# A reciprocal root for four layer norms: ACT's square root and one Newton step, or a guess from the bits and three Newton steps on DVE

## What was changed

The root of 1 / (variance + epsilon) is no longer taken by ACT. DVE shifts the bits of the number right by one, subtracts that from a constant, reads the result as a float, and makes three Newton steps on it. The two semaphores between DVE and ACT go, and so does ACT's part, `norm_root`, at its four places.

```diff
+ROOT_BITS = 0x5F3759DF
...
-mv_ready rstd_ready const_ready step_dve stored
+const_ready step_dve stored
...
                 step(v.tensor_scalar(veps[:, b, :], mv[:, b, :, 1], EPS, None, ALU.add))
-                v.reciprocal(rinv[:, b, :], veps[:, b, :]).then_inc(S["mv_ready"], 1)
+                bits = root[:, b, :].bitcast(I32)
+                step(v.tensor_scalar(bits, veps[:, b, :].bitcast(I32), 1, None, ALU.arith_shift_right))
+                step(v.tensor_scalar(bits, bits, -1, ROOT_BITS, ALU.mult, ALU.add))
...
             def norm_newton(b, layer):
-                dve.wait_ge(S["rstd_ready"], B * layer + b + 1)
-                step(v.tensor_tensor(rinv[:, b, :], root[:, b, :], root[:, b, :], ALU.mult))
-                step(v.tensor_tensor(rinv[:, b, :], rinv[:, b, :], veps[:, b, :], ALU.mult))
-                step(v.tensor_scalar(rinv[:, b, :], rinv[:, b, :], -0.5, 1.5, ALU.mult, ALU.add))
-                step(v.tensor_tensor(rstd[:, b, :], rinv[:, b, :], root[:, b, :], ALU.mult))
+                for last in (False, False, True):
+                    step(v.scalar_tensor_tensor(out=rinv[:, b, :], in0=root[:, b, :], scalar=-0.5, in1=root[:, b, :],
+                                                op0=ALU.mult, op1=ALU.mult))
+                    step(v.tensor_tensor(rinv[:, b, :], rinv[:, b, :], veps[:, b, :], ALU.mult))
+                    step(v.scalar_tensor_tensor(out=(rinv if last else root)[:, b, :], in0=rinv[:, b, :],
+                                                scalar=0.5 if last else 1.5, in1=root[:, b, :], op0=ALU.add, op1=ALU.mult))
+                step(v.tensor_tensor(rstd[:, b, :], rinv[:, b, :], root[:, b, :], ALU.add))
...
-            def norm_root(b, layer):
-                act.wait_ge(S["mv_ready"], B * layer + b + 1)
-                f(root[:, b, :], rinv[:, b, :], ACT.Sqrt).then_inc(S["rstd_ready"], 1)
```

More of the change, by code:

```diff
@@ L1669, in _ @@
                     adapter_relu(0, 7, 0, P, bdn)
-                if (g, u) == (5, 9):
-                    norm_root(0, 0)
                 if (g, u) == (6, 11):
@@ L1685, in _ @@
             silu(0, 4, 5, 6, 7)
-            norm_root(1, 0)
             copy_norm(1, 5, 0)
@@ L1798, in _ @@
                     adapter_relu(0, 7, 1, AD, ab1)
-                if tick == 97:
-                    norm_root(0, 1)
                 if tick == 104:
@@ L1811, in _ @@
             gelu(0, 3, 4)
-            norm_root(1, 1)
             copy_norm(1, 7, 1)
```

## The computation

```python
x = x + _L0_attn_ref(_L0_cond_ref(x, ...), ...)
x = x + _L0_ffn_ref(_L0_cond2_ref(x, ...), ...)
x = x + _L1_attn_ref(_L1_cond_ref(x, ...), ...)
x = x + _L1_ffn_ref(_L1_cond2_ref(x, ...), ...)

def _L0_cond2_ref(hidden, profile_ids, down_w, down_b, up_w, up_b, ln_g, ln_b):
    ...
    z = jax.nn.relu(jnp.einsum('bsh,bhk->bsk', hidden, Wd) + bd)
    y = hidden + jnp.einsum('bsk,bkh->bsh', z, Wu) + bu
    mu = jnp.mean(y, axis=-1, keepdims=True)
    var = jnp.mean(jnp.square(y - mu), axis=-1, keepdims=True)
    return (y - mu) * jax.lax.rsqrt(var + EPS) * g + b

def _L1_cond2_ref(...):        # the same shape of work, bottleneck of 32
    ...
    normed = (x - mean) * jax.lax.rsqrt(var + LN_EPS)
    return normed * gamma[language_ids][:, None, :] + beta[language_ids][:, None, :]
```

## The kernel as it stood

| what | us |
|---|---|
| median of 3 runs (lowest, highest) | 476.39 (474.88, 478.92) |
| the profiled execution's own time | 478.41 |
| its span | 476.4 |
| PE busy | 425.3 (89%) |
| DVE busy | 294.0 (62%) |
| ACT busy | 233.5 (49%) |
| POOL busy | 111.4 (23%) |
| chain that ended last, by engine | PE 58%, DVE 14%, ACT 6% |

### One profiled run, no edit

How to read it: one execution, slowest core, us unless ns; L and a number is a source line. 1 busy time by engine, 2 the same in 40 slices (tenths; PEclk the granted TensorE clock), 3 DMA queues, 4 the chain that set the end, 5 groups by cost and what they waited for, 6 DMA issues and landing times.

```text
span 476.4 us, 7864 instructions
## 1 busy us (share of the span) xinstructions
PE 425.3 (89%) x2811; PEld 264.6 (56%) x2811; DVE 294.0 (62%) x666; ACT 233.5 (49%) x446; POOL 111.4 (23%) x137
## 2 busy tenths in 40 slices
PE   7979989999888988988798887999999998888896
PEld 5666222233232573374454455999799876752544
DVE  2989988786933454846778641665367445754572
ACT  1410767675777635726666444453553355432340
POOL 7201111111110110001543220664257233311000
PEclk9979999999999999999899788999999999888999
DMA  6381268300011000372165002000000000000000
GB/s 180 125 197 67 53 140 176 67 2 1 3 29 35 0 1 1 115 191 56 56 172 136 5 20 60 0 1 1 1 2 1 1 1 0 1 1 0 1 22 23
DMA packets 29339, 23.19 MB, mean 49 GB/s; under 512 B 14590, under 2 KB 26262, under 8 KB 29302
## 3 DMA queue, kind: packets, MB, share of 16 engines
q1 hardware_dynamic: 29302, 22.70, 18.6%
HBM read 17.23 MB, written 5.24 MB: 47 GB/s over the span
## 4 chain that ended last, share of the span: by engine, by line
PE 58%; DVE 14%; SPq 9%; DMA 6%; ACT 6%; issue 5%; POOL 0%; DVEq 0%; ACTq 0%; POOLq 0%
PE ps L964 8%; PE ps L972 8%; PE ps L534 5%; SPq L347 4%; PE ps L504 3%; PE ps L524 3%; SPq L303 3%; DMA KS<-parts_layer 3%; PE ps L670 2%; PE ps L952 2%; DVE negm L1089 2%; PE ps L846 2%; PE ps L899 2%; PE ps L935 2%; PE ps L687 1%
## 5 line engine op out<-in xcount | busy, mean ns | idle before, releaser
L1657 ACT ACTIVATE PT<-ps 128x512 f32<-128x512 f32 x128 | 69.1, 602 | 51.2 <-PE ps L524 51.0
L1089 DVE TENSOR_REDUCE negm<-ps 128x1 f32<-128x512 f32 x128 | 81.1, 681 | 17.1 <-PE ps L504 16.8
L1920 POOL TENSOR_TENSOR late<-late 128x544 f32<-128x544 f32 (+1 forms) x36 | 41.8, 1162 | 72.4 <-ACT late L1782 72.3
L964 PE MATMUL ps<-late 128*128 128x136 f32 x384 | 54.0, 285 | 0.9 <-DVE late L1489 0.8
L504 PE MATMUL ps<-KS,QS 72*128 72x512 bf16 x128 | 50.6, 395 | 4.6 <-DMA KS<-parts_layer 3.7
L964 PEld LDWEIGHTS ps<-late 128*128 128x128 f32 x384 | 49.5, 194 | 3.8 <-DVE late L1489 3.4
L1782 ACT ACTIVATE late<-ps 128x544 f32<-128x544 f32 x48 | 29.9, 624 | 43.9 <-PE ps L964 43.9
L524 PE MATMUL ps<-QS,KS 75*128 75x512 bf16 x128 | 47.1, 382 | 3.9 <-DMA QS<-negT 2.2
L1478 DVE SCALAR_TENSOR_TENSOR late<-ps,late 128x544 f32<-128x544 f32 (+1 forms) x36 | 22.8, 636 | 34.7 <-ACT late L1782 34.5
L972 PE MATMUL ps<-late 128*128 128x136 f32 (+1 forms) x288 | 40.7, 283 | 2.6 <-DVE late L1478 2.6
L972 PEld LDWEIGHTS ps<-late 128*128 128x128 f32 x288 | 38.1, 196 | 6.1 <-DVE late L1478 4.7
(11 more groups left out here) (249 smaller groups left out, 743.2 us busy)
## 6 DMA issues: line engine op xcount, KB each, us to landing
QS<-parts_layer SPq DMA_DIRECT2D x24, 120.0 KB
KS<-parts_layer SPq DMA_DIRECT2D x24, 120.0 KB
QS<-parts_layer SPq DMA_DIRECT2D x24, 96.0 KB
KS<-parts_layer SPq DMA_DIRECT2D x24, 96.0 KB
parts_layer<-early SPq DMA_DIRECT2D x16, 128.0 KB, 3.6
parts_layer<-QS SPq DMA_DIRECT2D x8, 160.0 KB, 1.8
parts_layer<-early SPq DMA_DIRECT2D x8, 160.0 KB, 1.9
xT<-in_xT SPq DMA_DIRECT2D x2, 256.0 KB, 3.0
```

The source lines that it names most:

```text
L964: r = mm(head_ps(l, j, 0, WA), Wl[l][:, j, 0:P], Wl[l][:, j, :], start=True, stop=True)
L1089: v.tensor_reduce(negm[:, g % 2, u:u + 1], bank(m % 3), AX.X, ALU.max, negate=True).then_inc(S["smax_done"], 1)
L1657: f(PT[:, k % 2 * 4 + n % GH, :], bank(3 + n % 3), ACT.Exp, scale=MAPS).then_inc(S["exp_done"], 1)
L1920: g_.tensor_tensor(Fl[l][:, :, at:WA], Wl[l][:, :, at:WA], W2l[l][:, :, at:WA], ALU.subtract).then_inc(S["f_ready"], 1)
```

## Timing with the edit

Slower: a run takes 1.3% more time than it did.

The kernel became slower: the ratio to the kernel before is 1.0127, with a 95% interval from 1.0092 to 1.0161. Ratios here leave out runs that lie over 1.5% above the fastest run of their kernel (with one Newton step that is seven of twelve, so that its ratio flatters it), and the mean of all runs stands beside them where it tells something else.

What follows compares the result with a forecast made beforehand. Each norm was held bounded where it stands: DVE without a gap in the first, DVE's small operations racing PE or other engines in the rest. Terms of +3.1 us, less perhaps one, gave about +2: 478.5 us, range 474.3 to 482.0.

Steps and rivals of the forecast that it cites:

- The direction: Whole kernel: slower, by about 2 us; slower by over 1% was given a chance of 0.18.
- +1.5: First norm: the end moves by DVE's 1.5 us, as PE's idling for ACT lies under DVE's gapless stretch.
- +0.6: Second norm: DVE's 1.5 us longer chain, less a slack of 0.9 before PE's transposes.
- +0.7: Third norm: net 0.7 us later; ACT's states come about 0.5 earlier, but Newton steps precede the states PE awaits.
- +0.3: Fourth norm: 0.3 us stands before PE's wait for DVE; the Newton steps hide under 4.58 us of products.
- The table loads that go away: First norm: PE no longer idles 1.24 us for ACT, but that lies under DVE's work and returns nothing.
- PE's last wait there: First norm: PE's last wait was said to be for DVE's row maxima; no size given.
- less perhaps one for ACT's earlier states elsewhere: Outside the four norms' terms: ACT's earlier states return perhaps 1 us, taking +3.1 to about +2.

## Review

### Why the prediction was wrong

**The main cause.** The change took 5.3 us more by the means of all runs (484.0 us against 478.7, standard errors 0.7 and 0.4), and at the same granted clock 2.6 to 3.5 us more. It puts seven more small DVE operations into each norm, about 0.2 us each, ahead of results that PE waits for. Two profiled executions with the same mean granted clock, 0.950, took 483.64 us (the kernel before, in a second profile of it) and 487.14 us (the change). From matmul to matmul the change is later by 1.86 us at the first norm (batch 0, layer 0), 0.67 at the second (batch 1, layer 0), 0.66 at the third (batch 0, layer 1) and 0.33 at the fourth (batch 1, layer 1): 3.5 us, as much as the whole. That it comes out so closely is in part luck, since outside the norms the falls of the clock lie at different places in the two and happen to come out even. At the first norm PE's wait for a row maximum grew from 0.60 to 1.96 us, while its wait of 1.24 us for ACT went; at the third its wait for a state grew from 0.96 to 2.23 us. With one Newton step in place of three (six operations fewer, ACT's roots still gone) the second norm's loss was gone and 1.18 us of the first's, and the kernel took 481.0 us on average (standard error 1.0), 3.0 less than the change. It was also granted a higher clock (0.960 against 0.954), so not all of the 3.0 is shown to be the operations' own.

**Where it was right.** The direction was right, and the terms of the sum: +1.5, +0.6, +0.7 and +0.3 were forecast for the four norms, 3.1 together, against 1.86, 0.67, 0.66 and 0.33 measured. The table loads that go away were held to lie beside DVE's work in the first norm and to return nothing. With the whole change made and ACT's roots put back into a tile that nobody reads, the way through the first norm took 23.04 us, against 22.98 without them. (The row maximum was called PE's last wait there; a wait of 0.29 us for ACT stands behind it, at 132.31 us of the timeline before, and changes nothing in the sum.) The first pair of profiles shows 3.9 us at the first norm, since only one of the two had the fall of the clock there; 2.1 us of that are not the change's.

**The third norm**, inside the iterated inverse, is the least certain term. PE's transposes of its result come 1.1 us later (12.99 us after a common matmul, against 11.90 in the second profile of before, and 11.97 in the first, which ran at a lower clock there). By a matmul 24.4 us along, the lag is 3.0 us (27.39 against 24.40), but in the change a fall of the clock lies in this stretch (mean granted clock 0.905) and in the second profile of before none does (1.00); over 40 us, with 0.916 and 0.914 granted, 0.66 us are left. With one Newton step, and no fall of the clock, these 40 us took 36.54 us, so where the clock falls moves more here than the change does.

**The step that failed** is the one that took the sum from 3.1 to 2: "less perhaps one for ACT's earlier states elsewhere". Next to nothing of it was found. In the long stretches between the norms where the clock is full, the change takes as long as the kernel before: 31.18 us in both from the first norm to the second, 88.38 us against 88.38 and 88.37 ahead of the third, 26.14 us in both behind the fourth, and only behind the second 0.1 to 0.2 us less (34.91 against 34.98 and 35.08). With ACT's loads back the kernel goes through the norms no slower than the change itself, but for 0.4 us by the third norm's transposes, where its granted clock was lower (0.81 against 0.96).

**What the sum put at nothing, without a reason,** is TensorE's clock. Over all runs its mean granted share was 0.9605 before and 0.9543 after. Among runs that were granted 0.955 to 0.9625, the kernel before took 479.5 us on average (14 runs) and the change 482.1 (6 runs), 2.6 us more. With the 3.5 us of the two executions at 0.950 that leaves some 2 to 3 of the 5.3 us, which go with the lower clock. Why the change is granted less is open. That PE waits longer for DVE doesn't explain it alone: with ACT's roots put back PE's wait for the row maximum was the same 1.96 us and the mean granted share 0.944; with the first norm's Newton steps spread out, PE's waits were 0.58 us and the clock fell there all the same; and in the kernel before, profiled again, it fell there too.

**The range** ended at 482.0 us. The forecast of 478.5 us is about 2 us on top of 476.39 us, the median of three runs of before; over 40 runs the mean of before is 478.7, so about 2 us of the miss are the base and not the change.

### What to carry to other kernels

Taking a table load of ACT away gains little where the next wait is for another engine: at the first norm PE's wait of 1.24 us for ACT went, and its wait for DVE grew from 0.60 to 1.96 us. A chain of dependent operations on tiny tiles costs by its count: seven more on 128x4 numbers put 1.4 us on DVE's path at each norm, and PE was 0.3 to 1.9 us later for it, by what else it had to do there. Before a small difference between two traces is explained, look at the granted clock in both, and take a second profile of the kernel before, if possible one with the same granted clock: one place showed 2 us of difference between two profiles of the same kernel.

### What the runs showed of the hardware

- The same kernel is granted different clocks from run to run: the kernel before lay between 0.943 and 0.971 of full over 40 runs, and its time between 473.7 and 484.0 us. Eight products of L535 in the change took 1.05 us at the full level and 1.91 us at the lower one.
- One 128x4 operation of DVE (L1152) took 0.96 us instead of 0.16 at the third norm: it began at 415.60, while a POOL operation ran from 415.22 to 416.55, and ended at 416.56. The Trainium skill, "SBUF — State Buffer", section "Who interferes with whom", says that a DVE instruction with two SBUF inputs contends with a GpSimd instruction that reads SBUF. It calls the port pair that they share an exclusive lock and says that the order of issue decides who blocks. The trace agrees: the DVE operation, the later of the two, ended 0.01 us after the POOL operation.
- A table load of ACT took 1283 ns in every case, and where the next activation waited for no other engine it began about 0.01 us behind it (load at 121.67, root at 122.97 in the kernel before). The Trainium skill, "ScalarE: Activation LUTs", section "What ACT_TABLE_LOAD costs", gives the same 1283 ns and about 1380 ns of draining on top; no such time is seen on these traces.
